# Gate weights multiplied by VectorE from PSUM, probabilities times V with V as the weights, new orders

## The edit

In both mixtures the copy `ge` and GpSimd's product are gone. In mixture 0 VectorE multiplies the spread weights in PSUM with the input `xn_f` into `xw`, once for an expert, and both up matmuls read `xw`. In mixture 1 the spread weights go to bG once SiLU has read it, and VectorE multiplies them with `s_h`. In the attention, V (64 columns a head) is the weight operand and the transposed probabilities stream past it; head 0 writes partitions 0 to 63 of the bank and head 1 partitions 64 to 127, so the result comes out transposed and the step OT is gone. The row sums come from the exponential (`accum_out`); their reciprocals are spread to 128x256 by ScalarE, transposed by TensorE into the other half of the bank, copied by ScalarE and multiplied in by VectorE. The strings of `ORDER` are new for all engines.

```diff
-        out += [("PT", p, 0), ("PT", p, 1), ("O", p, 0), ("PT", p, 2), ("PT", p, 3), ("O", p, 1), ("OT", p)]
+        out += [("rinv", p, 0), ("PT", p, 0), ("PT", p, 1), ("rinv", p, 1), ("O", p, 0), ("PT", p, 2), ("PT", p, 3), ("O", p, 1)]
...
-        out += [("gate", u), ("weight", u)] + ([("down", u - 1)] if u else []) + [("up", u), ("hidden", u)]
+        if u < UNITS0:
+            out += [("gate", u), ("weight", u)] + ([("down", u - 1)] if u else []) + [("up", u), ("hidden", u)]
+        else:
+            out += [("gate", u), ("down", u - 1), ("up", u), ("weight", u), ("hidden", u)]
...
-    "pe": "uuauabaubabtuutbuutuuuutuuuuutuuttuuututuuttuuatautttuauauuaautauatbuuauabauatutbubtubtbtbubuuuu"
...
+    "pe": "uuuuaababuatubutbutuuutuutuuuuutuutuuuttuuttuuutatatuutaatuauuuauabatbuuttauauauatbubtbubuubbtut"
...
-        V = sb("V", [P, NW, 2, DH + 1])
+        V = sb("V", [P, NW, 2, DH])
...
-                def u_part(name, u):
-                    pool.wait_ge(silu, r.unit + (u + 1))
-                    pool.wait_ge(ge_sb, r.gel + (unit_kind(u)[4] + 1))
-                    nc.gpsimd.tensor_tensor(s_h[:, :], s_h[:, :], ge[:, :], ALU.mult).then_inc(weighed, 1)
-
-                take_turns("pool", streams(r, a_part, t_part, u_part))
+                take_turns("pool", streams(r, a_part, t_part))
...
                         for k in range(2):
                             w = t[2] // 2 * 2 + k
                             ins = nc.scalar.activation(probs[:, h, w, :], b[:, k * 2 * WIN:(k + 1) * 2 * WIN], ACT.Exp,
-                                                       bias=nmax[:, h, w:w + 1])
+                                                       bias=nmax[:, h, w:w + 1], accum_out=rsum[:, w, h:h + 1])
                         ins.then_inc(t_sem(t), 1)
                     if t[0] == "PT":
                         t_ready(act, r, t)
                         at = P if t[2] < 2 else 0
                         copy(probsT[:, t[2] % 2, at:], b[:, at:]).then_inc(t_sem(t), 1)
-                    if t[0] == "OT":
+                    if t[0] == "rinv":
+                        w = slice(2 * t[2], 2 * t[2] + 2)
+                        act.wait_ge(rinved, r.b * (2 * HP) + (2 * t[1] + t[2] + 1))
+                        copy(sums[:, w, :].rearrange("p w (h d) -> p w h d", h=2),
+                             rinv[:, w, :].unsqueeze(3).to_broadcast([P, 2, 2, DH])).then_inc(spread, 1)
+                    if t[0] == "O":
                         t_ready(act, r, t)
-                        copy(OT[:, t[1] % 2, :], b[:, :]).then_inc(t_sem(t), 1)
+                        copy(sums[:, 2 * t[2]:2 * t[2] + 2, :].rearrange("p w d -> p (w d)"), b[:, HT:S]).then_inc(scaled, 1)
...
-                    if name == "weight":
-                        act.wait_ge(e_full, r.gel + (g + 1))
-                        copy(ge[:, :], bU[:, :]).then_inc(ge_sb, 1)
...
+                    if t[0] == "rinv":
+                        w = slice(2 * t[2], 2 * t[2] + 2)
+                        if t[1:] == (0, 0):
+                            dve.wait_ge(stored, r.b * 16 + 16)
+                        for k in range(2):
+                            t_ended(dve, r, ("S", t[1], 2 * t[2] + k))
+                        V_.reciprocal(rinv[:, w, :], rsum[:, w, :]).then_inc(rinved, 1)
                     if t[0] == "O":
-                        n = 2 * t[1] + t[2] + 1
-                        w = range(2 * t[2], 2 * t[2] + 2)
-                        if (t[1], t[2]) == (0, 0):
-                            dve.wait_ge(stored, r.b * 16 + 16)
-                        t_ready(dve, r, t)
-                        out4 = b[:, 0:4 * (DH + 1)].rearrange("p (w h d) -> p w h d", w=2, h=2)
-                        V_.reciprocal(rinv[:, :, :], out4[:, :, :, DH]).then_inc(rinved, 1)
-                        dve.wait_ge(rinved, r.b * (2 * HP) + n)
-                        V_.tensor_tensor(O[:, w[0]:w[0] + 2, :].rearrange("p w (h d) -> p w h d", h=2), out4[:, :, :, 0:DH],
-                                         rinv[:, :, :].unsqueeze(3).to_broadcast([P, 2, 2, DH]),
+                        dve.wait_ge(scaled, r.b * (2 * HP) + (2 * t[1] + t[2] + 1))
+                        V_.tensor_tensor(OT[:, t[1] % 2, t[2] * HT:(t[2] + 1) * HT], b[:, 0:HT],
+                                         sums[:, 2 * t[2]:2 * t[2] + 2, :].rearrange("p w d -> p (w d)"),
                                          ALU.mult).then_inc(t_sem(t), 1)
...
+                    if name == "weight":
+                        dve.wait_ge(e_full, r.gel + (unit_kind(u)[4] + 1))
+                        if u < UNITS0:
+                            V_.tensor_tensor(xw[:, :], bU[:, :], xn_f[:, :], ALU.mult).then_inc(weighed, 1)
+                        else:
+                            V_.tensor_tensor(s_h[:, :], bG[:, :], s_h[:, :], ALU.mult).then_inc(weighed, 1)
+                        return
                     dve.wait_ge(u_full, r.unit + (u + 1))
-                    if has_weight(u):
-                        dve.wait_ge(weighed, r.wei + (u + 1))
-                    else:
-                        dve.wait_ge(silu, r.unit + (u + 1))
+                    dve.wait_ge(silu, r.unit + (u + 1))
+                    if u >= UNITS0 and has_weight(u):
+                        dve.wait_ge(weighed, r.gel + (unit_kind(u)[4] + 1))
                     V_.tensor_tensor(hu[:, :], bU[:, :], s_h[:, :], ALU.mult).then_inc(h_ready, 1)
...
                     if t[0] == "O":
-                        for w in range(2):
+
+                        tiles = ((2, 1, 0, 2), (1, 0, 0, 1), (3, 3, 1, 1)) if t[2] else ((0, 1, 0, 2), (1, 3, 1, 1))
+                        for n, (key, at, to, wide) in enumerate(tiles):
                             for h in range(2):
-                                keys = (0, 1) if t[2] or w else (1,)
-                                for k in keys:
-                                    ins = mm(b[:, (2 * w + h) * (DH + 1):(2 * w + h + 1) * (DH + 1)],
-                                             probsT[:, h, (2 * w + k) * P:(2 * w + k + 1) * P],
-                                             V[:, 2 * t[2] + w + k - 1, h, :], start=k == keys[0], stop=k == 1)
-                    if t[0] == "OT":
-                        ins = transposes(b, [O[:, w, :] for w in range(NW)])
+                                mm(b[h * DH:(h + 1) * DH, to * WIN:(to + wide) * WIN], V[:, key, h, :],
+                                   probsT[:, h, at * WIN:(at + wide) * WIN], start=n == 0, stop=n == len(tiles) - 1)
+                        pe.wait_ge(spread, r.b * (2 * HP) + (2 * t[1] + t[2] + 1))
+                        ins = transposes(b[:, HT:S], [sums[:, 2 * t[2] + w, :] for w in range(2)])
...
                         if not begins:
                             pe.wait_ge(silu, r.unit + u)
+                            if u > UNITS0:
+                                pe.wait_ge(weighed, r.gel + e)
                         mm(bG[:, :], g, src[:, :], start=True, stop=True).then_inc(g_full, 1)
                     if name == "weight":
-                        pe.wait_ge(h_ready, r.unit + (u + 1))
-                        mm(bU[:, :], sel, gates[:, :], start=True, stop=True).then_inc(e_full, 1)
+                        if u < UNITS0:
+                            pe.wait_ge(h_ready, r.unit + (u + 1))
+                        else:
+                            pe.wait_ge(silu, r.unit + (u + 1))
+                        mm((bU if u < UNITS0 else bG)[:, :], sel, gates[:, :], start=True, stop=True).then_inc(e_full, 1)
                     if name == "up":
-                        if sel is not None:
-                            pe.wait_ge(ge_sb, r.gel + (e + 1))
-                        mm(bU[:, :], up, src[:, :], start=True, stop=True).then_inc(u_full, 1)
+                        if u < UNITS0 and sel is not None:
+                            pe.wait_ge(weighed, r.gel + (e + 1))
+                        mm(bU[:, :], up, xw[:, :] if u < UNITS0 else src[:, :], start=True, stop=True).then_inc(u_full, 1)
```

More of the change, by code:

```diff
@@ L93 @@
                  "fc0", "fc1", "fc2", "fc3", "mproj"},
-           "t": {"xn1_T", "route1", "q", "k", "V", "S", "PT", "O", "OT", "gates1_T", "out", "final_T"},
+           "t": {"xn1_T", "route1", "q", "k", "V", "S", "PT", "O", "gates1_T", "out", "final_T"},
            "u": {"gate", "weight", "down", "up"}, "r": set()},
@@ L97 @@
                   "prep_T", "gate_T", "gates0_T", "ln2_T", "fc0", "fc1", "fc2", "fc3"},
-            "t": {"xn1_T", "route1", "q", "k", "V", "S", "PT", "OT", "gates1_T"},
-            "u": {"gate", "weight", "down"}, "r": {"r0"}},
+            "t": {"xn1_T", "route1", "q", "k", "V", "S", "rinv", "PT", "O", "gates1_T"},
+            "u": {"gate", "down"}, "r": {"r0"}},
     "dve": {"a": {"stats1", "norm1", "ang_k", "ang_v", "ang_q", "prep_stats", "prep_norm", "route0", "hart", "proj",
                   "stats2", "norm2", "mproj", "join"} | HAM_NAMES,
```

(58 more changed lines are left out.)

## The computation

```python
x = L0_attn_x                                   # 16 x 512 x 128
xn = layernorm(x)
s = quaternion_layers(xn)                       # 4 layers: q, k, v, Hamilton products, filter, MLP
g = silu(mixture0(xn))                          # 8 experts of 256, top 2
x = x + s * g
xn = layernorm(x)
s = window_attention(xn)                        # 16 heads of 64, windows of 128 with one before
g = silu(mixture1(xn))                          # 32 experts of 64, top 4, and a shared one
x = x + s * g

# mixture: for each expert e, ge is its gate weight per token
h = silu(xt @ w_gate[e]) * (xt @ w_up[e])
out = out + ge[:, None] * (h @ w_down[e])

# window attention, per head and window
attn = softmax(where(mask, mask_value, bq @ bk.T))   # 128 x 256
out = attn @ bv                                      # 128 x 64
out = heads_joined(out) @ W_out
```

## Baseline

| | us |
|---|---|
| median of three launches | 4,642.92 |
| the profiled execution's own time | 4,640.55 |
| its span | 4,638.4 |
| PE busy in the span | 4,192.1 (90%) |
| PEld busy | 2,600.6 (56%) |
| DVE busy | 3,669.8 (79%) |
| ACT busy | 3,218.0 (69%) |
| POOL busy | 2,038.7 (44%), 697.7 of it the 512 products `s_h<-s_h,ge` |
| window 2000 to 2500 us: PE, DVE, ACT, POOL | 467.29, 424.73, 372.16, 233.54 |
| mean granted TensorE clock | 0.96 of full speed |

### Its profile

The page is one execution under the profiler, slowest core; times in us unless marked ns, Lnnn a source line. Parts: engine busy times, 40 slices in busy tenths (PEclk is TensorE's granted clock), DMA queues, the critical chain, the costliest instruction groups (busy, mean ns, idle before and its releaser), DMA issues.

```text
span 4638.4 us, 63863 instructions
## 1 busy us (share of the span) xinstructions
PE 4192.1 (90%) x20080; PEld 2600.6 (56%) x20208; DVE 3669.8 (79%) x8562; ACT 3218.0 (69%) x6111; POOL 2038.7 (44%) x2033
## 2 busy tenths in 40 slices
PE   5769999999999989999999998989999898999979
PEld 3436656565565656656565565656556565665655
DVE  4768788897887879788887888879788887978843
ACT  2447767677776767777677776767777776777745
POOL 1234445444444444445444444544454444444523
PEclk8779999999999999999999999999999999999989
DMA  4011011011111111111011111101111111111100
GB/s 131 14 28 27 25 32 40 22 32 34 27 30 30 34 29 28 28 33 35 25 29 35 28 27 32 39 22 33 30 30 30 32 34 28 29 29 30 35 21 21
DMA packets 144422, 148.27 MB, mean 32 GB/s; under 512 B 27748, under 2 KB 107932, under 8 KB 143960
## 3 DMA queue, kind: packets, MB, share of 16 engines
q1 hardware_dynamic: 144088, 144.19, 11.9%
HBM read 22.45 MB, written 4.19 MB: 6 GB/s over the span
## 4 chain that ended last, share of the span: by engine, by line
PE 58%; DVE 19%; ACT 14%; issue 5%; POOL 3%; SPq 1%; DMA 0%; DVEq 0%; POOLq 0%; ACTq 0%
PE bT L1329 7%; PE bU L1367 7%; DVE acc L955 6%; PE bA L1177 6%; PE bC L1374 5%; PE bG L1360 5%; PE bT L1161 5%; PE bA L1267 4%; DVE tmp L955 4%; PE bA L1258 4%; DVE nmax L1103 3%; PE bT L1287 3%; PE bT L1342 2%; PE bT L1313 2%; PE bT L1317 2%
## 5 line engine op out<-in xcount | busy, mean ns | idle before, releaser
L644 POOL TENSOR_TENSOR s_h<-s_h,ge 128x512 f32<-128x512 f32 x512 | 697.7, 1363 | 1265.3 <-ACT ge L654 1038.8
L955 DVE TENSOR_TENSOR acc<-acc,tmp 128x512 f32<-128x512 f32 x768 | 628.5, 822 | 7.9
L1374 PE MATMUL bC<-hu,w_d 128*128 128x512 f32 x1056 | 575.8, 628 | 7.1 <-DVE hu L1142 7.1
L955 DVE TENSOR_TENSOR tmp<-comps 128x512 f32<-128x512 f32 x768 | 566.1, 740 | 9.0
L753 ACT ACTIVATE probs<-bT,nmax 128x256 f32<-128x256 f32 x1024 | 410.1, 475 | 171.3 <-DVE nmax L1103 168.8
L1142 DVE TENSOR_TENSOR hu<-bU,s_h 128x512 f32<-128x512 f32 x528 | 361.2, 684 | 206.2 <-PE bU L1367 116.8
L776 ACT ACTIVATE s_h<-bG 128x512 f32<-128x512 f32 x528 | 314.7, 596 | 285.1 <-PE bG L1360 210.7
L1329 PEld LDWEIGHTS bT<-V,probsT 128*128 128x128 f32 x3584 | 437.4, 196 | 101.8 <-issue 92.3
L1329 PE MATMUL bT<-V,probsT 128*128 128x65 f32 x3584 | 451.1, 279 | 39.4 <-ACT probsT L654 33.1
L631 POOL TENSOR_TENSOR rot<-rot,sinT 128x512 f32<-128x512 f32 x256 | 337.6, 1319 | 323.8 <-DMA rot<-raw 321.7
L622 POOL TENSOR_TENSOR comps<-comps 128x255 f32<-128x255 f32 (+1 forms) x384 | 281.1, 734 | 323.6 <-ACT comps L700 323.6
(11 more groups left out here) (200 smaller groups left out, 9340.6 us busy)
## 6 DMA issues: line engine op xcount, KB each, us to landing
rot<-raw SPq DMA_DIRECT2D x1024, 64.0 KB, 2.0
comps<-comps SPq DMA_DIRECT2D x384, 120.0 KB
x_ld<-in_L_attn_x SPq DMA_DIRECT2D x66, 128.0 KB, 2.3
comps<-comps SPq DMA_DIRECT2D x384, 8.0 KB
out<-O SPq DMA_DIRECT2D x16, 256.0 KB, 2.3
w_a<-in_L_attn_W_qkv SPq DMA_DIRECT2D x1, 1536.0 KB, 15.1
w_fc<-in_L_attn_fc_w SPq DMA_DIRECT2D x1, 1024.0 KB, 9.6
w_g<-in_L_ffn_w_gate SPq DMA_DIRECT2D x1, 1024.0 KB, 5.9
```

The source lines that it names most:

```text
L644: nc.gpsimd.tensor_tensor(s_h[:, :], s_h[:, :], ge[:, :], ALU.mult).then_inc(weighed, 1)
L955: V_.tensor_tensor(dst, i0, i1, op).then_inc(ham[h], 1)
L1374: ins = mm(bC[:, :], down, hu[:, :], start=u in (0, UNITS0), stop=u in (UNITS0 - 1, UNITS - 1))
```

## On the chip

Faster: a run takes 2.4% less time than it did.

The changed kernel takes 4,531.66 us (median of four launches, 4,519.72 to 4,534.8) against 4,643.47 us before: ratio 0.9758, 95% interval 0.9736 to 0.978, so 112 us or 2.4% less. The profiled execution took 4,534.8 us, its span is 4,532.9 us.

What follows compares the result with a forecast made beforehand. The prediction took TensorE to bound the kernel, VectorE second. From 4,643 us it took off 187 us of TensorE work and added 45 us for more waits for VectorE: about 4,500 us, range 4,400 to 4,640.

Steps and rivals of the forecast that it cites:

- TensorE bounds: Steady part of the run: TensorE 93% busy, VectorE 85%, TensorE 58% of the chain of waits; TensorE time comes first.
- The product costs 1.85 us per head pair in place of 3.31, 187 us saved: Attention, probabilities times V: TensorE's time per head pair falls from 3.31 to 1.85 us, 187 us over 128 pairs.
- column halves that overlap: Probabilities times V: two heads write different column halves and overlap, 1.85 us per pair; one after the other, 3.0 us.
- the ratio of the score matmuls: Score matmuls, heads in row halves: eight 256-column records took 1.06 us against 1.72 by price; ratio applied to V's product.
- The transposes stay at four per pair: Attention on TensorE: the change leaves four transposes per head pair; no time was charged for them.
- TensorE ends near 4,005 us: TensorE's total busy time after the change, with 187 us less work in the product with V.
- Gate weights: VectorE gets 263 us, 50 come back, it ends near 3,880: Both mixtures: 384 products at 684 ns add 263 us; less GpSimd work returns 50; VectorE ends near 3,880 us.
- 45 us charged to more waits for VectorE: Whole kernel: 45 us of TensorE's 187 us saving is lost waiting for VectorE, now almost as full.
- The row sums of the exponential: ScalarE in the attention: row sums listed after 512 half-size copies (197 us), with no size given.
- The way to the other side: Column halves don't overlap, TensorE gains only 40 us, other costs add 90: 4,690 us; chance of over 0.2% slower 0.14.

## Review

### Why the prediction was right, and which of its terms were off

The prediction was 4,500 us, in a range of 4,400 to 4,640; measured 4,532 us. The main cause of the outcome is the one it named: TensorE bounds the kernel, and the product of the probabilities with V costs it less, because the two heads write different column halves and run beside each other. When the changed kernel was given that work back, by making part of the product twice with orders and all other steps unchanged, TensorE was busy 4,188.9 us as before the change (4,192.1) and the whole gain was gone: 4,645 against 4,641 us. That the rest of the change comes to nothing is a sum of parts that cancel, and the prediction had not priced all of them.

- **TensorE bounds.** It held 58% of the chain before and holds 51% after. The exchange is not one to one: 153 us of busy time put back cost 113 us; 50 us, put back by issuing all matmuls of one head before those of the other, cost 43.
- **The product costs 1.85 us per head pair in place of 3.31, 187 us saved.** The new price was met: 0.83 + 1.02 = 1.85 us in the mean over 1000 to 3000 us. The old one was read from one case of each form. Between 1000 and 3000 us its smaller group of records takes 1.41 us in the mean, not 1.52, so a pair takes 3.19, a saving of 1.34 us or 172 us. Counted from start to next start over the whole run the product fell from 414 to 240 us, 175 less. The term was some 12 to 15 us too large.
- **The reason given for it, column halves that overlap, is what the trace shows.** In the changed kernel the records start in pairs, one of each head, 7 ns apart, in both groups of a pair. A group of twelve takes 1.02 us; one head's six records, where they run alone, start 0.27, 0.22 and then 0.11 us apart, 0.93 us in all (an estimate from the run with the heads' matmuls one after the other). So the second head costs almost nothing. By the same steps a pair without any overlap would take about 3.3 us, an estimate, where the prediction had 3.0 and the old product took 3.19: fewer and narrower records alone would have saved little or nothing. That the ratio of the score matmuls, whose heads lie in row halves, would hold for column halves too was a guess; it held (1.85 of 3.0). The Trainium skill, page "TensorE: Matmul & The Clock Gate", Part 3 on packing small matmuls, says that matmuls given different tiles of the array run in it concurrently; this trace agrees (pairs 7 ns apart).
- **"The transposes stay at four per pair."** Their number did, their price didn't. The four of the reciprocals take TensorE 78 us from start to next start, the four of the result that they replace took 58: 20 us more.
- **TensorE ends near 4,005 us.** It ended at 4,036: product 175 less, these transposes 20 more, all the rest together 1 less. In that rest hides a term that the prediction didn't have, the clock. TensorE was busy at the lower of its two levels for 293 us before and 168 after; a down-projection record of 512 columns takes 592 ns at the higher and 1,062 at the lower level. So 125 us less at the lower level is about 55 us of TensorE's time, an estimate, and other records took about as much more at the same level; which, and why, is open. With the product made partly twice the clock stayed high (0.976; before 0.960), so it isn't the time saved in the product that raised it; with the same steps in the orders of before it was 0.951, so the relief needs the new orders. What it is worth in the kernel's time no run isolates.
- **Gate weights: VectorE gets 263 us, 50 come back, it ends near 3,880.** The first number was right (261). The second was the worst miss: VectorE ended at 3,694 us, only 24 more than before. Counted from start to next start, the new products add 238 us; the two large groups of products from SBUF give back 75 and 29, the normalisation 42, the reciprocals of the row sums 18, and many small groups the other 50. That GpSimd's traffic is what lengthens the first three is shown by filling GpSimd again: the same products went to about 860 ns and the normalisation from 388 to 654, VectorE's busy time rose by 500 us and the kernel's by 590, while products that read PSUM kept their 683 ns. The Trainium skill, page "SBUF — State Buffer", summary of rules, says that of a VectorE operation with two SBUF inputs and a GpSimd operation that reads SBUF, the later one waits for the other; this trace agrees for the two large groups.
- **45 us charged to more waits for VectorE.** TensorE's busy time fell by 156 us and the time by 112, so 44 us were given back. The size was right. That VectorE's waits took it isn't shown: its share of the chain grew from 19% to 31%, but how much of that is this loss no run isolates.
- **The row sums of the exponential, named but left without a price.** They bring 1,024 accumulator reads of 202 ns, 207 us of records, of which 85 us are busy time of ScalarE. Leaving the row sums out moved the kernel's ratio to the time before from 0.9758 to 0.9748, inside the intervals: no term was missing there.
- **The way to the other side, halves that don't overlap, at 4,690 us.** No run made that case. With all matmuls of head 0 ahead of head 1's the kernel took 4,575 us, but the heads still ran beside each other: wholly in the group of eight records, and in the group of twelve from 0.49 us on.
- **The new orders had no term.** They needed one, as a condition: the same steps in the orders of before, with the new steps put in, took 4,853 us, 321 more. A part alone in the old orders took 4,900 us (gate weights) or 4,728 (attention); a part put back in the new orders left 4,785 (attention back) or 4,966 (gate weights back). The longer chain through the bank that gate matmul, selector and VectorE's product now share is one place: TensorE waits 165 to 171 us there in the old orders and 40 in the new.

So the mechanism was right, and the nearness of 4,500 to 4,532 is in part luck: the orders, the clock and the dearer transposes had no term, and in this kernel they come to little together.

What stays open is what the gate weights' part is worth by itself. In every run that had it otherwise the orders fitted less well too. All that is shown is that the rest of the change (gate weights, row sums, transposes, orders, and the higher clock that comes with them), with TensorE's saving in the product taken out, comes to nothing: 4,645 against 4,641 us.

### What to carry to other kernels

To learn what a saving on the bounding engine is worth, give that engine the same time back by repeated work in the new kernel and leave the order alone, and compare the granted clock beside the busy time; taking a part of a change out, or putting one in, can unsettle a fixed order by more (here 85 to 434 us) than the whole change is worth (112). Before a run is read as "without overlap", look at the starts of single records: the order in the program didn't decide it here. Price a group by its mean over a long window, not by one instance. When work moves from GpSimd to VectorE and reads PSUM there, count what VectorE's other SBUF operations get back: here it paid most of the move.

### What was not expected of the hardware

- An order that doesn't fit costs more than the whole change gains: 4,853 against 4,532 us with the same steps.
- GpSimd products with SBUF inputs (688 of 128x384, 796 us) cost VectorE 500 us of busy time. The normalisation, one SBUF input, grew most in proportion, from 388 to 654 ns; the products with a PSUM input not at all.
- A row sum of the exponential is an instruction of its own on ScalarE, 202 ns for 128x1; over 1,024 of them the busy time is 85 us, as they overlap with their neighbours.
- Two heads in two column halves run beside each other even when one stands wholly ahead of the other in the program. With four records of head 0 in front, head 1 starts 13 ns after it, and eight records take 0.82 us either way; with six in front it starts 0.49 us late, 5 ns after head 0's third record, and twelve records take 1.50 us in place of 1.02. In both cases head 1's first record starts right behind the fourth record before it. Why the fourth, no run tells.
- TensorE's mean granted clock went from 0.960 to 0.973 with fewer busy us, and stayed at 0.976 when the work was put back.
